# The last batch's channel mixing: fp32 operands against half-precision high and low parts in three passes

**Profiler page.** How to read it: one execution, slowest core, us unless ns; L and a number is a source line. 1 busy time by engine, 2 the same in 40 slices (tenths; PEclk the granted TensorE clock), 3 DMA queues, 4 the chain that set the end, 5 groups by cost and what they waited for, 6 DMA issues and landing times.

```text
span 1884.3 us, 25145 instructions
## 1 busy us (share of the span) xinstructions
PE 1704.8 (90%) x8352; PEld 867.2 (46%) x8352; DVE 1376.0 (73%) x2025; ACT 1296.9 (69%) x1768; POOL 1362.7 (72%) x1062
## 2 busy tenths in 40 slices
PE   2989989888886699999999898999999899999998
PEld 1434434354453355455555454555555444444443
DVE  7677777888888899787889999687888754443111
ACT  1588888887676788777678888677778882224442
POOL 1477777777766899777778999777788994336653
PEclk8999999999998899999999999999999999999999
DMA  3122222378752335677743336677732359964332
GB/s 113 34 90 88 91 90 90 120 251 276 258 193 83 95 118 202 236 244 248 254 142 114 118 118 219 220 248 259 248 120 82 108 171 362 336 232 132 116 117 84
DMA packets 225488, 316.57 MB, mean 168 GB/s; under 512 B 17776, under 2 KB 159312, under 8 KB 225360
## 3 DMA queue, kind: packets, MB, share of 16 engines
q1 hardware_dynamic: 225360, 314.96, 49.1%
HBM read 179.77 MB, written 134.74 MB: 167 GB/s over the span
## 4 chain that ended last, share of the span: by engine, by line
PE 57%; DVE 20%; ACT 8%; POOL 8%; issue 7%; DMA 0%; ACTq 0%; SPq 0%; DVEq 0%
PE psum L965 26%; PE psum L910 12%; PE psum L921 9%; PE psum L944 8%; ACT L472 2%; DVE Z L700 2%; DVE trf L706 2%; DVE pol L725 2%; ACT Z L447 2%; DVE fold L695 2%; DVE fold L696 2%; DVE bst L544 2%; ACT sq L461 1%; POOL conv_in L347 1%; POOL pol L359 1%
## 5 line engine op out<-in xcount | busy, mean ns | idle before, releaser
L965 PE MATMUL psum<-conv_in,convw 128*128 128x512 f16 x2880 | 642.0, 379 | 7.9 <-DVE outs L748 5.5
L965 PEld LDWEIGHTS psum<-conv_in,convw 128*128 128x128 f16 x2880 | 277.5, 97 | 367.3 <-issue 35.4
L921 PE MATMUL psum<-Grow,split 128*128 128x512 f16 x1536 | 378.2, 399 | 51.0 <-DVE Z L700 43.4
L944 PE MATMUL psum<-Gcol,Z 128*128 128x254 f16 (+1 forms) x2208 | 278.3, 273 | 4.7 <-issue 4.7
L910 PE MATMUL psum<-arena,mixw 128*128 128x512 f32 x512 | 249.4, 616 | 34.1 <-issue 34.1
L491 ACT ACTIVATE outs<-psum,gn 128x512 f32<-128x512 f32 x128 | 99.6, 778 | 257.9 <-PE psum L965 187.4
L347 POOL TENSOR_TENSOR conv_in<-x1t,conv_in 128x1560 f16<-128x1560 f32 x64 | 205.6, 3212 | 84.4 <-ACT conv_in L485 84.4
L921 PEld LDWEIGHTS psum<-Grow,split 128*128 128x128 f16 x1536 | 153.6, 104 | 244.7 <-issue 92.0
L363 POOL TENSOR_TENSOR sq<-sq,pol 128x512 f32<-128x512 f32 x128 | 173.4, 1354 | 125.7 <-ACT sq L468 125.6
L461 ACT ACTIVATE sq<-trf 128x512 f32<-128x512 f32 x256 | 147.2, 623 | 149.9 <-DVE trf L713 97.1
L944 PEld LDWEIGHTS psum<-Gcol,Z 128*128 128x128 f16 x2208 | 215.6, 98 | 70.4 <-issue 37.4
(11 more groups left out here) (158 smaller groups left out, 2407.3 us busy)
## 6 DMA issues: line engine op xcount, KB each, us to landing
pol_dram<-pol SPq DMA_DIRECT2D x128, 512.0 KB, 2.9
arena<-pol_dram SPq DMA_DIRECT2D x128, 512.0 KB, 5.5
x1t<-x_dram SPq DMA_DIRECT2D x64, 640.0 KB, 4.7
raw<-x SPq DMA_DIRECT2D x64, 512.0 KB, 4.3
arena<-x SPq DMA_DIRECT2D x128, 256.0 KB, 5.3
x_dram<-arena SPq DMA_DIRECT2D x256, 128.0 KB, 2.8
out<-outs SPq DMA_DIRECT2D x256, 128.0 KB, 2.4
Zmid<-Z SPq DMA_DIRECT2D x184, 2.0 KB
```

What stands on the lines that cost most here:

```text
L921: ins = T.matmul(psum[:, f, :], split[:, k, xt, f, c, kb, :], Grow[:, gt, kb].rearrange("p i r -> p (i r)"), start=(kb, xt, gt) == terms[0 ...
L944: ins = T.matmul(dst, Z[:, m % 2, f, zt, ri, P * j:P * j + P], Gcol[:, gt, c0:c0 + 2 * w], start=(ri, zt, gt) == terms[0], stop=f == 1 and ...
L965: ins = T.matmul(psum[:, 5 + n, :], convw[:, b % 2, wt, (0, 2, 1)[n], kx, :], conv_in[:, k % 2, xt, blocks, 4 - kx:4 - kx + W], start=(kx, ...
```

**Starting point.**

| what | value |
|---|---|
| time, median of 3 runs | 1886.77 us (1885.92 to 1888.38) |
| the profiled execution's own time | 1886.26 us |
| its span | 1884.3 us |
| TensorE busy | 1704.8 us, 90% |
| VectorE, ScalarE, GpSimd busy | 73%, 69%, 72% |
| share of the chain that ended last: TensorE, VectorE | 57%, 20% |
| line 910, all fp32 mixing matmuls, 512 instructions | 249.4 us |
| line 461, ScalarE, 128x512 fp32, mean of one | 623 ns |
| line 363, GpSimd, 128x512 fp32, mean of one | 1354 ns |

**Computes.**

```python
# x: (4, 32, 256, 256) float32; _frft_1d is a chirp, FFT, chirp, inverse FFT, chirp
def _L0_conv_ref(x, alpha, w):                     # w: (32, 64)
    Y = _frft2d(x.astype(jnp.complex64), alpha, alpha)
    out = jnp.concatenate([jnp.abs(Y), jnp.angle(Y) / PI], axis=1)
    return jnp.einsum('oc,bchw->bohw', w, out).astype(x.dtype)

def _L1_conv_ref(x, weight):                       # weight: (32, 32, 5, 5)
    ...                                            # reflect padding, circular convolution by FFT

def _gn(v, G=16, eps=1e-5):
    ...                                            # 16 groups of channels, mean and variance

x = x + _L0_conv_ref(_gn(x), L0_conv_alpha, L0_conv_w)
x = x + _L1_conv_ref(_gn(x), L1_conv_weight)
```

**Patch.** For the last batch alone, each unit's magnitude (scaled by 2^-12) and angle are split into a half-precision high part (ScalarE) and the rest (VectorE for the magnitude, GpSimd for the angle), one step ahead of the unit's mixing, in buffers of the channel input that are free by then. The mixing weights are split likewise, once, in steps 6 and 7, with a scale from their largest magnitude that a small TensorE matmul averages over the partitions. A unit's mixing becomes six half-precision matmuls (high by high, low by high, high by low, for magnitude and angle), and the addition of x applies the inverse scale. The other three batches stay as they were.

```diff
+        def unit_halves(u):
+            return raw[:, u % 4].rearrange("p c k w -> p (c k w)").bitcast(F16)\
+                .rearrange("p (z j t w) -> p z j t w", z=2, j=2, t=2)
...
 # gpsimd
+            def unit_lo_angle(u):
+                pool.wait_ge(S["mx_hi"], u - ALONE + 1)
+                G.tensor_tensor(unit_halves(u)[:, 1, :, 1], polin[:, u % SLOTS, :, 1], unit_halves(u)[:, 0, :, 1], ALU.subtract)\
+                    .then_inc(S["mx_lo1"], 1)
...
                 if channel(n - 2) and not wide(n - 2):
                     sum_of_squares(n - 2)
+                for u in units_at(n + 1):
+                    if u >= ALONE:
+                        unit_lo_angle(u)
                 if chunk_at(n, 2) is not None:
                     chunk_differences(chunk_at(n, 2))
...
 # scalar
+            def unit_hi(u):
+                s = u % SLOTS
+                act.wait_ge(S[f"pol_in{s}"], loads(u, SLOTS))
+                act.wait_ge(S["mix_mm"], u - 3)
+                A.activation(unit_halves(u)[:, 0, :, 0], polin[:, s, :, 0], ACT.Copy, scale=MAG_SCALE)
+                A.copy(unit_halves(u)[:, 0, :, 1], polin[:, s, :, 1]).then_inc(S["mx_hi"], 1)
...
                     channel_hi(n + 2)
+                for u in units_at(n + 1):
+                    if u >= ALONE:
+                        unit_hi(u)
                 if chunk_at(n, 2) is not None:
                     chunk_hi(chunk_at(n, 2))
...
 # vector
+            def weight_maximum():
+                w = outs[:, 0].rearrange("p j w -> p (j w)")[:, 0:2 * P].rearrange("p (t c) -> p t c", t=2)
+                V.tensor_scalar(w[:, 0], mixw[:, 0], 1.0 / MAG_SCALE, None, ALU.mult)
+                link(V.tensor_copy(w[:, 1], mixw[:, 1]))
+                V.tensor_reduce(mixs[:, 0:1], w.rearrange("p t c -> p (t c)"), AX_X, ALU.min)
+                link(V.tensor_reduce(mixs[:, 1:2], w.rearrange("p t c -> p (t c)"), AX_X, ALU.max))
+                link(V.scalar_tensor_tensor(mixs[:, 1:2], mixs[:, 0:1], -1.0, mixs[:, 1:2], ALU.mult, ALU.max))
+                V.tensor_scalar(mixs[:, 0:1], mixs[:, 1:2], 2.0 ** -60, None, ALU.add).then_inc(S["mw_max"], 1)
+
+            def weight_halves():
+                w = outs[:, 0].rearrange("p j w -> p (j w)")[:, 0:2 * P].rearrange("p (t c) -> p t c", t=2)
+                dve.wait_ge(S["mw_sum"], 1)
+                V.tensor_scalar(mixs[:, 1:2].bitcast(I32), psum[:, 4, 12:13].bitcast(I32), 0x7F800000, None, ALU.bitwise_and)\
+                    .then_inc(S["mw_read"], 1)
+                dve.wait_ge(S["mw_read"], 1)
+                V.tensor_scalar(mixs[:, 3:4], mixs[:, 1:2], 1.0 / W_SCALE, None, ALU.mult)
+                link(V.reciprocal(mixs[:, 2:3], mixs[:, 1:2]))
+                link(V.tensor_scalar(mixs[:, 2:3], mixs[:, 2:3], W_SCALE, None, ALU.mult))
+                link(V.tensor_scalar(mixw16[:, :, 0], w, mixs[:, 2:3], None, ALU.mult))
+                V.scalar_tensor_tensor(mixw16[:, :, 1], w, mixs[:, 2:3], mixw16[:, :, 0], ALU.mult, ALU.subtract)\
+                    .then_inc(S["mw_ready"], 1)
+
+            def unit_lo_magnitude(u):
+                dve.wait_ge(S["mx_hi"], u - ALONE + 1)
+                V.scalar_tensor_tensor(unit_halves(u)[:, 1, :, 0], polin[:, u % SLOTS, :, 0], MAG_SCALE, unit_halves(u)[:, 0, :, 0],
+                                       ALU.mult, ALU.subtract).then_inc(S["mx_lo0"], 1)
...
-                V.tensor_tensor(res[:, s], psum[:, mix_bank(u), :].rearrange("p (j w) -> p j w", j=2), res[:, s], ALU.add)\
-                    .then_inc(S["x1_done"], 1)
+                if u >= ALONE:
+                    V.scalar_tensor_tensor(res[:, s], psum[:, mix_bank(u), :].rearrange("p (j w) -> p j w", j=2), mixs[:, 3:4],
+                                           res[:, s], ALU.mult, ALU.add).then_inc(S["x1_done"], 1)
+                else:
+                    ...
...
                 if units:
                     add_mixed(units[1])
+                for u in units_at(n + 1):
+                    if u >= ALONE:
+                        unit_lo_magnitude(u)
+                if n == 6:
+                    weight_maximum()
+                if n == 7:
+                    weight_halves()
...
 # tensor
-                for t in range(2):
-                    ins = T.matmul(psum[:, mix_bank(u), :], mixw[:, t, :], polin[:, s, :, t, :], start=t == 0, stop=t == 1)
+                if u >= ALONE:
+                    pe.wait_ge(S["mw_ready"], 1)
+                    pe.wait_ge(S["mx_lo0"], u - ALONE + 1)
+                    pe.wait_ge(S["mx_lo1"], u - ALONE + 1)
+                    terms = [(t, xz, wz) for t in range(2) for xz, wz in ((0, 0), (1, 0), (0, 1))]
+                    for t, xz, wz in terms:
+                        ins = T.matmul(psum[:, mix_bank(u), :], mixw16[:, t, wz, :], unit_halves(u)[:, xz, :, t, :],
+                                       start=(t, xz, wz) == terms[0], stop=(t, xz, wz) == terms[-1])
+                else:
+                    ...
...
+                if n == 6:
+                    pe.wait_ge(S["mw_max"], 1)
+                    bank_free()
+                    T.matmul(psum[:, 4, 12:13], ones[:, :], mixs[:, 0:1], start=True, stop=True).then_inc(S["mw_sum"], 1)
+                    sums_read["mw_read"] = 1
```

More of the change, by code:

```diff
@@ L29 @@
 W_SCALE = 128.0
+MAG_SCALE = 2.0 ** -12
 EPS = 1e-5
@@ L101, in frft_conv_kernel @@
         quadm = sb("quadm", [P, P])
+        mixw16 = sb("mixw16", [P, 2, 2, P], F16)
+        mixs = sb("mixs", [P, 4])
         ones = sb("ones", [P, P])
@@ L120, in frft_conv_kernel @@
             s1_mm z_hi z_lo zmid_in0 zmid_in1 s2_mm odd_done y_free sq_done sum_done r_done d_done p_done rec_done q_done u_done sgn_done ang_done
-            pol_out0 pol_out1 pol_out2 pol_out3 mix_mm x1_done st2_done
+            mw_max mw_sum mw_read mw_ready mx_hi mx_lo0 mx_lo1 pol_out0 pol_out1 pol_out2 pol_out3 mix_mm x1_done st2_done
             gn2_v gn2_p gn2_read gn2_a gn2_done link2 w_ready
@@ L731, in add_mixed @@
                 dve.wait_ge(S[f"res_in{s}"], loads(u, SLOTS))
-                V.tensor_tensor(res[:, s], psum[:, mix_bank(u), :].rearrange("p (j w) -> p j w", j=2), res[:, s], ALU.add)\
-                    .then_inc(S["x1_done"], 1)
+                if u >= ALONE:
+                    V.scalar_tensor_tensor(res[:, s], psum[:, mix_bank(u), :].rearrange("p (j w) -> p j w", j=2), mixs[:, 3:4],
+                                           res[:, s], ALU.mult, ALU.add).then_inc(S["x1_done"], 1)
+                else:
+                    V.tensor_tensor(res[:, s], psum[:, mix_bank(u), :].rearrange("p (j w) -> p j w", j=2), res[:, s], ALU.add)\
+                        .then_inc(S["x1_done"], 1)
                 dve.wait_ge(S["x1_done"], u + 1)
@@ L908, in mix @@
                     bank_free()
-                for t in range(2):
-                    ins = T.matmul(psum[:, mix_bank(u), :], mixw[:, t, :], polin[:, s, :, t, :], start=t == 0, stop=t == 1)
+                if u >= ALONE:
[7 more added lines that the diff above has]
+                else:
+                    for t in range(2):
+                        ins = T.matmul(psum[:, mix_bank(u), :], mixw[:, t, :], polin[:, s, :, t, :], start=t == 0, stop=t == 1)
                 ins.then_inc(S["mix_mm"], 1)
```

**Effect.** The edit hardly moved the run time (+0.29%).

The changed kernel takes 1892.11 us (median of 11 runs, 1888.45 to 1897.79), the kernel before, run beside it, 1887.15 us (1885.72 to 1890.14). The ratio is 1.0029, with a 95% interval of 1.0019 to 1.0040: slower by 5 us. The profiled execution took 1896.35 us, 4 us above the median; the profile of before, 1886.26 us, lies a little under its own. Differences between these two profiles are therefore a few us larger than those between the medians.

The account below looks back on a forecast made before the run. TensorE was taken as the bound where the change acts: 1886.8 us, less 13 for faster mixing, plus 3 for transfers, 1 for the first unit and 4 for the weights' preparation, gives 1882 us, range 1874 to 1893 us.

Parts of the forecast that it names:

- 13 less 3 and 1: Last batch's mixing: 13 us saved over 32 units, 3 us lost to transfers, 1 us before the first unit.
- Six half-precision matmuls take 1.30 us for a unit: Last batch's mixing on TensorE: six matmuls at 0.217 us replace 1.715 us of fp32, 0.41 us less per unit.
- All of that, 13 us, lies on the path: Last mixing stage: TensorE never idles from 1559 us, so 13 us over 32 units shortens the path setting the end.
- The transfers, with a DMA share of 1.02, will bind a little: Last mixing stage: steps shrinking from 8.21 to 7.4 us ask about a tenth more of transfers; 3 us lost.
- The first unit costs 1 us more: Before the last batch's first unit: its load can't start before the last channel is stored; 1 us lost.
- The preparation of the weights costs 4 us: Opening, step 6: the one-column matmul waits for VectorE's copy and six chained operations; TensorE starts some 4 us late.
- The strongest way to slower: Last mixing: late loads and engines in series stretch steps from 8.21 to 8.6 us; 1897 us with preparation; slower 0.23.

**Why the prediction was wrong.**

It forecast 1882 us, faster than before; the kernel takes 1892.1 us, 5.0 us more than before. The main cause of the outcome is the one-column matmul that the change puts on TensorE in the opening: with the weights' preparation alone, and the old fp32 mixing, the kernel lost 4.9 us (ratio 1.0028, against 1.0029 for the whole change), and with only that matmul and the weights' halves put at the end of step 8 the changed kernel took 1887.0 us, ratio 0.9997. The second half of the outcome is that the mixing, meant to pay for this, gave 2.4 us in its stage instead of the 9 (13 less 3 and 1) that the forecast counted on.

- *Six half-precision matmuls take 1.30 us for a unit, where fp32 took 1.715.* Right: two units take 2.59 us in the trace.
- *All of that, 13 us, lies on the path; the transfers and the earlier deadline of the loads give 3 us back, since ScalarE and GpSimd are busy for a third of the time.* This is the step that failed. The stage needs 115 us of matmuls and took 125.7 us: 11 us were given back. Busy shares were the wrong measure. The split stands in the program order of GpSimd and ScalarE ahead of the convolution's own preparation, and waits there for loads; so a late load delays the low parts of the convolution's input, and TensorE waits mostly in the convolution, not in the mixing. The same order also makes ScalarE wait for GpSimd: some 42 us in the stage, against 17 with the order turned. With the weights prepared in step 0 instead, the stage took 125.4 us; with, beside that, the split put behind the convolution's instructions, 122.0; with half of the loads left out, 118.7; with both, 116.4 and no gap. The turned order has a price of its own, a wait of 2.3 us just before the stage; so late loads are the main part of what was given back, 6.7 us, and the order at most 3.4. The Trainium skill (Perfetto Trace Analysis, "Tensor Engine Instruction (MATMUL, LD_WEIGHTS)") says that "ACT/DVE/GPSIMD are strict FIFO"; the turned order agrees, as it moved the waits without any change of work.
- *The transfers, with a DMA share of 1.02, will bind a little.* Right in kind, too small: leaving half of the loads out returned 6.7 us of the stage. In the kernel before, about the same traffic left TensorE without an idle gap in the stage. There no engine needed a unit until its matmuls did; that this is the reason is argued, as no run moved the loads' deadline alone.
- *The first unit costs 1 us more.* In the change's order TensorE doesn't wait before the first mixing at all (1567.93 us, no gap).
- *The preparation of the weights costs 4 us.* About right in size, 4.9 us measured alone, and some 6 us gained back by moving the matmul. The place and the parts were wrong. The matmul stands one channel earlier than the prediction took it to, behind the sum at 106.86 us in the old trace; it waits 4 to 5.6 us, for the maximum and, since it writes the same bank and the program guards that, for VectorE to read the channel sums; behind the wait TensorE's next twelve matmuls run wholly or mostly at the lower clock, 2.0 to 2.5 us more; and the next sum waits 1.47 us until VectorE has read the new column.
- *The strongest way to slower: late loads stretch the sixteen steps.* They did stretch them from the 7.2 us that the matmuls need, but only to 7.9 us, not beyond the 8.21 of before; by themselves they would have left the kernel faster.

The sum by measured terms is 4.9 - 2.4, 2.5 us, against a difference of 5.0 us. The interval of the 4.9 is 3.4 to 7.4 us and that of the 5.0 is 3.6 to 7.5 us, so what is missing isn't clear of noise. By the timelines, TensorE is 8.2 us behind after the opening both in the changed kernel and in that with the preparation alone, and 8.2 - 2.4, 5.8 us, lies in the interval.

The traces also show where single executions differ. With the preparation in step 0 the kernel gains 1.4 us where its stage gains 2.7 us, and its trace falls 2.2 us behind that of before between 363 and 427 us, where nothing was changed: 1.85 us of this are twelve matmuls that took 4.43 us where the kernel before took 2.58, the clock at its lower level. The changed kernel's profile loses some 4 us between 390 and 1010 us, 1.6 of them in the same twelve matmuls. These losses come and go without the change, as the last section shows. Whether an earlier issue of the loads, with more slots, would serve as well as fewer bytes wasn't tried.

**What to carry to other kernels.**

New work on an engine with idle time isn't free if it waits for something: an engine that works in program order passes the wait on to all that stands behind it, so look for what stands behind the new instruction and how much slack that has. Putting the work that waits for a load last in its step moves the wait off the other work; here a part of the wait then fell on the first mixing, and with half of the loads nothing was gained. A one-off preparation belongs where the waits are already, and a tiny matmul in TensorE's order costs at least its wait for the other engine. Transfers at a DMA share of 1.0 cost TensorE nothing here while only its matmuls needed the loads; a change that wants them a step earlier must count that as a cost.

**What the runs showed of the hardware.**

A wait of TensorE costs more than its length: after 3.98 and 5.62 us of idling, twelve matmuls of 512 columns took 5.08 and 4.56 us instead of 2.59, and after 2.3 us, twelve took 4.2 us. It isn't sure to happen: behind the same gap of 2.75 us at about 101 us, the 24 matmuls of a channel took 5.17 us from start to start in the kernel before and 6.86 us in the changed one, though nothing ahead of them had changed. Two of the kernels with half of the loads have the same program up to the last mixing and differ only in the order there (they ran on different chips); at about 398 us, behind idle gaps of 4.15 and 0.83 us in one and 4.09 and 0.83 us in the other, twelve matmuls took 4.37 us in the first and 2.58 us in the second (TensorE's timelines, one line of each):

```profile
398.58 4.54 PE L995 MATMUL psum<-Grow,split 128*128 128x512 f16 x12
```

```profile
397.97 2.75 PE L995 MATMUL psum<-Grow,split 128*128 128x512 f16 x12
```

So a single profile can differ from another by 2 us in such a place with no change in the program. Such falls fit the wider spread of the changed kernel's times, 9.3 us against 4.4 us of before, but no run showed that they are its cause.
